# A second attention parted at the keys of the last group instead of in the middle

### What does this kernel compute?

```python
x = L0_attn_x                                              # (2, 2048, 128)
x = x + 0.5 * _L0_ffn_ref(_layernorm(x), ...)              # 8 dense experts, silu(x@Wg)*(x@Wu)@Wd
x = x + _L0_attn_ref(_layernorm(x), ...)                   # 16 heads of 8, inside a stride group of 512
x = x + 0.5 * _L0_ffn_ref(_layernorm(x), ...)              # the same dense experts again
x = x + 0.5 * _L1_ffn_ref(_layernorm(x), ...)              # mixture: top 2 of 16 experts of width 64
x = x + _L1_attn_ref(_layernorm(x), ...)                   # 8 heads of 64, one shared key and value head,
                                                           # over all 2048 keys, norms around it
x = x + 0.5 * _L1_ffn_ref(_layernorm(x), ...)              # the same mixture again
```

### What does the change do?

The parting of the second attention is moved. The first phase now takes the keys of groups 0, 1 and 2 (96 steps, 12 to a head), the second those of group 3 (32 steps, 4 to a head), in one run of 128 steps. The mixture of groups 0, 1 and 2 (instead of 0 and 1) stands beside the last group's dense experts, one round to a step, and no attention step stands there. The mixture of group 3 follows; attention steps stand beside its first and last rounds, none beside its 8 live ones. P32, PH, PL, OS, OT and AOH now lie in the room of the gate weights WG, so the first attention step waits for the last product of the dense experts. 48 of the 128 row maxima come before the attention steps, the other 80 one to a step from step 23 on. The dense experts behind the first attention all use Silu on ScalarE instead of Tanh with a further VectorE operation. The diff, cut to its core:

```diff
--- before.py
+++ after.py
@@ -77,6 +77,14 @@
         X = sb("X", [P, NT, C])
         XTH = [sb(f"XTH{i}", [P, NT * P], F16) for i in range(2)]
         XTL = [sb(f"XTL{i}", [P, NT * P], F16) for i in range(2)]
+        gates = ExitStack()
+        P32 = sb("P32", [P, 4, GT], F32, gates)
+        PH = sb("PH", [P, RP, GT], F16, gates)
+        PL = sb("PL", [P, RP, GT], F16, gates)
+        OS = sb("OS", [P, 2, TG * (2 * D1 + 1)], F32, gates)
+        OT = sb("OT", [P, 2, TG, D1], F32, gates)
+        AOH = sb("AOH", [P, GT], F16, gates)
+        gates.close()
         WG = [sb(f"WG{i}", [P, E0, F0], F16) for i in range(2)]
         WU = [sb(f"WU{i}", [P, E0, F0], F16) for i in range(2)]
         WD = [sb(f"WD{i}", [P, E0, FCH, C], F16) for i in range(2)]
@@ -160,7 +168,8 @@
...
@@ -510,55 +508,54 @@
 
 
         MOE_N = closing_at[NG - 1] + A0["lo"] + 1
-        MOE_ALONE = 2 * PAIRS
-        LEAD = 14
-        A1_STEPS, A1_LAST = 64, 83
-        order_at, n, rounds = {}, MOE_N, list(range(-3, 2 * PAIRS + 11))
-
-
-        def give(n, part, *items):
-
-            order_at.setdefault(n, ([], []))[part].extend(items)
-
-        def round_of(r):
-
-            near = [("max", 0, 4 * (r - Q_AT - 1) + i) for i in range(4)] if 0 < r - Q_AT <= H1 else []
-            return [("moe", r, 0), ("moe", r, 1)] + near + ([("query", r - Q_AT, 0)] if 0 <= r - Q_AT < H1 else [])
-
-        Q_AT = PAIRS + 10
-        while rounds[0] <= Q_AT:
-            give(n, 1, *[x for r in rounds[:2] for x in round_of(r)])
-            n, rounds = n + 1, rounds[2:]
-        for r in rounds:
-            give(n, 1, *round_of(r))
+        MOE_ALONE = NG * PAIRS
+        EARLY = 48
+        PHASES = ((0, 12), (96, 4))
+        A1_STEPS, A1_LAST = 128, 143
+        order_at, n = {}, MOE_N
+
+
+        def give(n, *items):
+
+            order_at.setdefault(n, []).extend(items)
+
+        step, early = -6, list(range(EARLY))
+        for r in range(-3, 3 * PAIRS + 11):
+            if r == 3 * PAIRS - 11:
+                n = max(n, (NG + 3) * FSTEPS + CF["lo"] + 1)
+            give(n, ("moe", r, 0))
+            if r > 3 * PAIRS:
+                give(n, *[("max", p, 0) for p in early[:3]])
+                early = early[3:]
+            give(n, ("moe", r, 1))
+            if 0 <= r - PAIRS - 10 < H1:
+                give(n, ("query", r - PAIRS - 10, 0))
             n += 1
-        step, back = -LEAD, list(range(2 * PAIRS, NG * PAIRS + 11))
-        while step < A1_STEPS + 5:
-            give(n, 0, ("att", 0, step), ("att", 0, step + 1))
-            give(n, 1, ("att", 0, step + 2))
-            if step == 13:
-                give(n, 1, ("back", 2 * PAIRS - 3, 0), ("back", 2 * PAIRS - 3, 1))
-            step += 3
+        while early:
+            give(n, *[("max", p, 0) for p in early[:3]])
+            early = early[3:]
+            if len(early) < EARLY - 36:
+                give(n, ("att", step, 0), ("att", step + 1, 0))
+                step += 2
             n += 1
-        n = max(n, FFN_N + CF["evac"] + 1)
-        for r in back:
+        while n < FFN_N + CF["lo"] + 1:
+            give(n, *[("att", step + i, 0) for i in range(3)])
+            n, step = n + 1, step + 3
+        for r in range(3 * PAIRS - 3, NG * PAIRS + 11):
             for half in range(2):
-                give(n, 1, ("back", r, half))
-                if step <= A1_STEPS + 6:
-                    give(n, 1, ("att", 0, step))
-                    step += 1
-                near = 4 * (r - NG * PAIRS - 2) + 2 * half
-                if 0 <= near < H1 * TG:
-                    give(n, 1, ("max", 1, near), ("max", 1, near + 1))
+                give(n, ("back", r, half))
+                if not 3 * PAIRS <= r < NG * PAIRS:
+                    give(n, *[("att", step + i, 0) for i in range(1 + half)])
+                    step += 1 + half
+            if r == NG * PAIRS:
+                RESUME = step
             n += 1
-        step = -LEAD
-        N_STEPS, A1_FROM = max(n, FFN_N + CF["lo"] + 1), step
-        FIRST_EXP1 = min(n for n in order_at if any(x[0] == "att" and x[2] >= 0 for x in order_at[n][0]))
-
-
-        def work(n, part):
-
-            return order_at.get(n, ((), ()))[part]
+        N_STEPS, A1_FROM = n, step
+
+
+        def work(n):
+
+            return order_at.get(n, ())
 
         def ffn_at(n):
 
...
@@ -572,7 +569,7 @@
 
         def by_silu(n):
 
-            return n <= FIRST_EXP or LAST_EXP < n < FIRST_EXP1
+            return n <= FIRST_EXP or n > LAST_EXP
 
         def tanh_steps(n):
 
...
-                        if (kind, x, y) == ("back", 2 * PAIRS, 0):
-
-                            att1_half_over(pe, att_s[1])
-                        if (kind, x, y) == ("back", 2 * PAIRS + 2, 1):
-
-                            pe.wait_ge(att_s[1]["oev"], 2 * HEADS)
-                        if (kind, x, y) == ("back", MOE_ALONE, 0):
-
-                            pe.wait_ge(s["prod"], FFN_N)
-                            pe.wait_ge(s["yt"], 2 * NG)
+                        if (kind, x, y) == ("back", 3 * PAIRS, 0):
+
+                            pe.wait_ge(att_s[1]["mx"], EARLY)
...
@@ -1011,7 +996,7 @@
 
 
         MG_BANK, MU_BANK, MY_BANK, MB_BANK = 3, 4, 5, 6
-        MOE_SPAN = dict(moe=(0, 2), back=(2, NG))
+        MOE_SPAN = dict(moe=(0, NG - 1), back=(NG - 1, NG))
         SECOND = (NG, NG + 1)
         CM = dict(evac=5, turn=6, add=6, stats=6, apply=7, tr=8, hi=8, lo=8, k=9, v=10)
         MOE_TAIL = max(CM.values()) + 1
@@ -1231,67 +1216,79 @@
 
 
 
-        W_BANK = 7
+        W_BANK, A_BANK = 5, C_BANK
         AVLAG, SPLIT_LAG = 5, 2
-        HEADS, ROUNDS, PER = H1, H1 // 2, A1_STEPS // H1
+        HEADS, ROUNDS = H1, H1 // 2
         OW = 2 * D1 + 1
         SCALE1 = float(D1) ** -0.5
-        A1 = dict(nm=-6, m_pe=-4, m_ev=-2, al=-1, sc=2, ot=14, add=15, mul=16)
-        T1 = dict(turn=26, split=27, project=30)
-
-
-
-        def max_order(ph):
-
-            return [(h, ck, i) for ck in (2 * ph, 2 * ph + 1) for h in range(HEADS) for i in range(TG)]
-
-        def far_max(k):
-
-            p, odd = divmod(k + LEAD, 2)
-            return HEADS * TG + p if 0 <= p < HEADS * TG and not odd else None
-
-        max_list = [max_order(0), max_order(1)]
+        A1 = dict(nm=(-6, -6), m_pe=(-4, -4), m_ev=(-2, -2), al=(None, -1), sc=(None, 2), ot=(18, 10),
+                  add=(None, 11), mul=(None, 12))
+        T1 = dict(turn=17, split=18, project=20)
+
+
+
+        max_list = [*[(h, ck, i) for ck in (0, 1) for h in range(4) for i in range(TG)],
+                    *[(h, 2, i) for h in range(4) for i in range(TG)],
+                    *[(h, ck, i) for h in range(4, HEADS) for ck in range(3) for i in range(TG)],
+                    *[(h, 3, i) for h in range(HEADS) for i in range(TG)]]
 
         def max_done(ph, h):
 
-            return ph * A1_STEPS + max(p for p, at in enumerate(max_list[ph]) if at[0] == h) + 1
-
-        def max_bank(ph, p):
-            if ph == 0:
-                return 3 + (p % 2 if p < HEADS * TG else 0)
-            return p % 2
-
-        def score_bank(ph, k):
-            return (2 if ph else 4) + k % 2
-
-        def out_bank(ph, w):
-            return 4 + w % 2 if ph else 6
-
-        def row_bank(ph):
-            return 6 if ph else C_BANK
-
-        def on_act(k):
-            return k % 8 != 7
-
-        def by_act_of(step):
-
-            return 7 * (step // 8) + min(step % 8 + 1, 7)
-
-        def head_at(k, what):
-
-            h, rest = divmod(k - A1[what], PER)
-            return h if rest == 0 and 0 <= h < HEADS else None
+            return max(p for p, (mh, ck, i) in enumerate(max_list) if mh == h and ck < 3 + ph) + 1
+
+        def max_at(k):
+
+            p = EARLY + k - RESUME
+            return p if EARLY <= p < len(max_list) else None
+
+        def tile_at(t):
+
+            ph = int(t >= PHASES[1][0])
+            first, per = PHASES[ph]
+            h, rest = divmod(t - first, per)
+            qh, j = divmod(rest, per // 2)
+            return ph, h, qh, j
+
+        def out_at(t):
+
+            ph, h, qh, j = tile_at(t)
+            return 2 * HEADS * ph + 2 * h + qh
+
+        last_of = {out_at(t): t for t in range(A1_STEPS)}
+        evict_of = {t + AVLAG + 1: w for w, t in last_of.items()}
+        SECOND_OUT = out_at(RESUME) + 1
+
+        def score_bank(t):
+            return t % 2
+
+        def out_bank(w):
+            return 6 if w >= SECOND_OUT and w % 2 else 2
+
+        def out_before(w):
+
+            return max([u + 1 for u in range(w) if out_bank(u) == out_bank(w)], default=0)
+
+        def on_act(t):
+            return t % 8 != 7
+
+        def by_act_of(t):
+
+            return 7 * (t // 8) + min(t % 8 + 1, 7)
+
+        def heads_at(k, what):
+
+            at = []
+            for ph, (first, per) in enumerate(PHASES):
+                if A1[what][ph] is not None:
+                    h, rest = divmod(k - first - A1[what][ph], per)
```

(228 more changed lines are left out.)

69 lines of the change are left out of this document (19 added, 50 removed).

### Where does the old version spend its time?

The page is one execution under the profiler, slowest core; times in us unless marked ns, Lnnn a source line. Parts: engine busy times, 40 slices in busy tenths (PEclk is TensorE's granted clock), DMA queues, the critical chain, the costliest instruction groups (busy, mean ns, idle before and its releaser), DMA issues.

```text
span 1141.6 us, 18022 instructions; the slowest of 8 cores (1137.7 to 1141.6 us)
## 1 busy us (share of the span) xinstructions
PE 974.9 (85%) x6094; PEld 451.2 (40%) x6094; DVE 837.2 (73%) x1452; ACT 692.5 (61%) x1204; POOL 582.8 (51%) x661
## 2 busy tenths in 40 slices
PE   5989898999899999999999988768998876777847
PEld 2434333333333343333333533323666532456722
DVE  4796688887788888887775477777876598765546
ACT  5766466666666666666667654355878642566713
POOL 4987333433433353343334554424998552477723
PEclk9999999999899999999999999999999997787757
DMA  8400100000010000000000000000000000000000
GB/s 222 132 1 2 28 1 1 25 5 1 1 28 1 1 17 12 1 2 1 1 1 1 1 1 1 1 1 1 1 1 2 1 1 0 1 2 1 1 1 9
DMA packets 20011, 14.63 MB, mean 13 GB/s; under 512 B 5040, under 2 KB 17232, under 8 KB 19920
## 3 DMA queue, kind: packets, MB, share of 16 engines
q1 hardware_dynamic: 19920, 13.48, 4.4%
HBM read 10.06 MB, written 0.26 MB: 9 GB/s over the span
## 4 chain that ended last, share of the span: by engine, by line
PE 51%; DVE 22%; issue 13%; POOL 8%; ACT 5%; DMA 1%; POOLq 0%; SPq 0%; DVEq 0%; ACTq 0%
PE PS L356 13%; PE PS L358 11%; PE PS L357 11%; DVE MX L1716 5%; PE PS L1727 4%; POOL PL L1471 3%; DVE SG L862 3%; PE PS L1692 3%; DVE H L874 2%; ACT SG L759 2%; DVE MX L1499 2%; POOL MHL L1166 1%; PE PS L1394 1%; PE PS L1330 1%; PE PS L1369 1%
## 5 line engine op out<-in xcount | busy, mean ns | idle before, releaser
L802 POOL TENSOR_TENSOR HL<-H,HH 128x512 f16<-128x512 f32 x256 | 301.1, 1178 | 383.3 <-ACT HH L766 380.8
L862 DVE SCALAR_TENSOR_TENSOR SG<-SG,PS 128x512 f32<-128x512 f32 x165 | 113.0, 685 | 74.3 <-ACT SG L759 72.7
L759 ACT ACTIVATE SG<-PS 128x512 f32<-128x512 f32 x165 | 98.6, 597 | 112.2 <-PE PS L358 110.9
L1716 DVE TENSOR_REDUCE MX<-PS 128x2 f32<-128x1024 f32 x128 | 155.7, 1217 | 13.6 <-PE PS L1698 13.6
L766 ACT CAST HH<-H 128x512 f16<-128x512 f32 x256 | 156.8, 613 | 13.8 <-DVE H L870 13.6
L1709 ACT ACTIVATE P<-PS 128x1024 f32<-128x1024 f32 x128 | 131.2, 1025 | 40.5 <-PE PS L1692 39.7
L1471 POOL TENSOR_TENSOR PL<-P,PH 128x512 f16<-128x512 f32 x112 | 132.3, 1194 | 35.1 <-ACT PH L1447 32.4
L874 DVE TENSOR_TENSOR H<-SG,PS 128x512 f32<-128x512 f32 x165 | 113.3, 687 | 5.7
L870 DVE SCALAR_TENSOR_TENSOR H<-SG,PS 128x512 f32<-128x512 f32 x91 | 62.1, 682 | 64.5 <-PE PS L358 44.0
L1442 ACT ACTIVATE P<-PS 128x512 f32<-128x512 f32 x128 | 77.9, 609 | 48.9 <-PE PS L1370 31.3
L1499 DVE TENSOR_REDUCE MX<-PS 128x1 f32<-128x512 f32 x128 | 83.5, 683 | 31.7 <-PE PS L1330 30.9
(11 more groups left out here) (265 smaller groups left out, 2031.4 us busy)
## 6 DMA issues: line engine op xcount, KB each, us to landing
WST<-in_L_ffn_Wg SPq DMA_DIRECT2D x8, 256.0 KB, 5.9
WST<-in_L_ffn_Wu SPq DMA_DIRECT2D x8, 256.0 KB, 5.5
WST<-in_L_ffn_Wd SPq DMA_DIRECT2D x8, 256.0 KB, 6.7
KR<-KQ SPq DMA_DIRECT2D x48, 32.0 KB, 1.9
QA<-KQ SPq DMA_DIRECT2D x48, 32.0 KB, 1.9
X<-in_L_attn_x SPq DMA_DIRECT2D x4, 256.0 KB, 7.5
RMD<-in_L_ffn_down_proj SPq DMA_DIRECT2D x1, 512.0 KB, 9.8
RWQ<-in_L_attn_Wq SPq DMA_DIRECT2D x1, 256.0 KB, 4.3
```

What stands on the lines that cost most here:

```text
L759: nc.scalar.activation(SG[:, n % 2, :], PS[:, ffn_bank(n, 0), :], ACT.Tanh, scale=0.5)\
L802: nc.gpsimd.tensor_tensor(HL[:, m % 4, :], H32[:, m % 4, :], HH[:, m % 4, :], ALU.subtract).then_inc(s["h"], 1)
L862: nc.vector.scalar_tensor_tensor(out=SG[:, n % 2, :], in0=SG[:, n % 2, :], scalar=1.0, in1=PS[:, ffn_bank(n, 0), :], op0=ALU.add, op1=ALU. ...
L1716: nc.vector.reduce_max(MX0[:, u % 2, i, 2 * pair:2 * pair + 2], PS[:, M0_BANK:M0_BANK + 2, :], AX.X)\
```

### How long did it take before?

| | value |
|---|---|
| median of 3 runs | 1144.63 us (1143.02 to 1247.21) |
| the profiled execution | 1143.44 us, span 1141.6 us on its slowest core |
| PE (TensorE matmul) busy | 974.9 us, 85% |
| DVE (VectorE) busy | 837.2 us, 73% |
| ACT (ScalarE) busy | 692.5 us, 61% |
| POOL (GpSimd) busy | 582.8 us, 51% |
| chain that ended last, by engine | PE 51%, DVE 22%, issue 13%, POOL 8%, ACT 5% |

### What happened to the run time?

The kernel now needs 1.5% less time.

The changed kernel takes 1126.94 us (median of 4 runs, 1126.78 to 1127.62) against 1144.77 us (median of 4, 1143.02 to 1247.21): the ratio is 0.985, 95% interval 0.9831 to 0.987. That is 1.5% less, inside a bound of 2%, and clear of the noise.

A forecast was written before the change was run, and what follows sets the result against it. Work unchanged, only which pieces share the engines; two Exps of 0.61 us set an attention step's floor. Terms 187, 40, 28, 114 and 58 sum to 427 us against 432 before, forecast 1138 us, range 1117 to 1163.

The forecast's parts named there:

- Up to the first Exp of the second attention: Dense steps 81 us, three groups' mixture 81, maxima and queries 25, together 187; then 18 more maxima before the attention steps.
- 2.2 us for a dense step: Stretch before the second attention: 37 dense steps at about 2.2 us each, 81 us in the changed kernel.
- Live rounds of group 3: Live rounds of the last group's mixture, after the first 20 attention steps: 28 us.
- a group's mixture alone: Kernel before, 890 to 980 us: two groups' mixture runs almost alone, 45 us each.
- The rest of the first phase at 1.5 us a step: Other 76 attention steps of the first phase: 1.5 us each, two Exps of 0.61 setting the floor, 114 us.
- 1.75, the rate read for the 64 steps: Second half of the attention in the kernel before: 64 steps in 112 us, 1.75 us each.
- 32 steps with a rescale at every fourth: Second phase of the attention, on the keys of group 3: 58 us.
- The sum: From 660 us to the end of the attention: 427 us after the change against 432 before.
- a group's mixture no longer alone: One group's mixture now stands beside other work: saves about 18 us.
- a lead-in: Lead-in without Exps between the attention's two halves: some 10 us saved.
- attention without dense steps: Attention no longer has dense steps beside it: gives back most of the two savings, 18 and 10 us.
- The way to the other side: Attention alone keeps 1.75 us or more, low clock lasts: 108 steps take 190 to 200 us; chance of slower 0.10.

### Why was the prediction right in direction and too small?

The main cause first. The change gained 19.5 us on the median core, and two runs part that sum. With the attention parted in the middle again and no attention step beside the last eleven mixture rounds, the kernel was back at 1141.9 us, against 1140.1 before. Parting late alone then brought it to 1132.2 us, and attention beside the last eleven mixture rounds to 1120.6 us. So the gain is these two, 9.7 and 11.6 us in this order, and the rest of the rebuilt schedule, above all a third group's mixture beside the dense experts for half of the attention, brought nothing (1.8 us the other way). The shares depend on what stands beside them: with the last rounds hidden and the row of maxima read one step earlier in both, the late parting was worth 15.4 us.

- **The forecast.** It said 1138 us, 0.6% faster. Measured were 1126.94 us, 1.5% faster. The direction holds, the size was off by a factor of more than two.
- **Up to the first Exp of the second attention: 199 us** (dense steps with three groups' mixture and 32 maxima 187, 18 further maxima 12). It took 196.9 us on the median core and 202 on the slowest. The sum held; its parts, 2.2 us for a dense step and 27 for a group's mixture beside them, were not measured apart.
- **Live rounds of group 3, the stretch with attention standing still: 28 us.** They left 20.4 us without an Exp. The prediction priced a group's mixture alone at 45 us, half of a stretch of 90. At 20.4 us for a group's live rounds, an estimate is that over half of that stretch was not live rounds but the chain behind them (additions, norms, keys and values) and the lead-in of the attention, and that chain now stands beside attention. With the last rounds bare again the stretch was 45.1 us. The prediction counted attention and rounds once only, so the hiding is in its sum, but it never named it as a saving; it is the larger of the two.
- **The rest of the first phase at 1.5 us a step: 114 us for 76 steps.** This is the step that failed, the largest misjudged term. From the 24th step to the 97th, 73 steps, the trace shows 99.8 us, 1.37 us a step. The 33 beside the mixture's last rounds took 49.4 us, 1.5 each, but where no mixture stands beside them 32 steps took 40.1 us, 1.25 each, close to the two Exps of 0.61 us. Late parting is what makes them so: parted in the middle, the same 32 steps have rescaled heads and took 51.5 us. The 1.5 was shaded down from 1.75, the rate read for the 64 steps of the kernel before in a window of 112 us. On that core their Exps fill only 99.9 us of the window, 1.6 a step, and heads were being rescaled there. With rescale, addition and division left out, that half took 86.0 us instead of 99.4 on the median core, 1.37 us a step: the rate read was that of attention with its head service and idle ends, not of attention alone.
- **32 steps with a rescale at every fourth: 58 us.** Measured 57.
- **The sum.** Its two sides were not cut alike. The 432 us of the kernel before ran to 1092 us, but its last Exp started at 1085; the 427 of the changed one count the steps up to the last Exp. Cut alike, the terms said 427 against 425, so no gain at all; that the forecast named the right direction rests on that slip more than on its terms, and is luck to that extent. Measured, the changed kernel needed 402 us on the median core to its last Exp and 407 on the slowest, so the terms were 20 to 25 us too large. The savings that the prediction named, a group's mixture no longer alone (18 us) and a lead-in (10), mostly given back by attention without dense steps, came out at nothing as a whole; the late parting, worth 9.7 us, had no term.
- **The way to the other side**, attention at 1.75 us a step or more under a longer low clock, near 1160 us. It did not come: in the changed kernel, from 910 to 1010 us, the clock was granted in full, with PE 84% busy. After a stretch of 44 us at 0.74, which the run with the last mixture rounds bare put in, the steps came at 1.2 us each and a clock of 0.99. In the kernel before, a core at 0.77 took 99.9 us for the second half and one at 0.86 took 97.2, but another at 0.85 took 99.8. The low clock there came with the waits of the rescale; without them it rose from 0.86 to 0.92.

On the clock, the rows show 1.00 (2.4 GHz all the time) from 910 to 1010 us, where PE was 84% busy, and 0.66, so 1.2 GHz for most of the time, in the last 58 us, where it was 57% busy. The Trainium skill's page "TensorE: Matmul & The Clock Gate" (Part 1) says that "the default state is throttled, and activity releases the throttle"; the trace agrees in these two stretches, and where the clock stood at 0.50 from 862 to 872 us after 16 us with PE 61% busy, and at 1.00 from 877 us on after PE had been 90% busy.

What stays open is why the late parting is worth its 10 us. It isn't fewer services, as heads are started and rescaled as often either way, and leaving out rescale, addition and division saved about the same, 13 us of the second half. What the starts of the Exps show is where the time is lost. Parted in the middle, some 5 us go ahead of step 65, where heads of 8 steps start more often than heads of 12, and 10 us in steps 81 to 96, which took 31.5 us against 21.4. Some 40 of the 80 late maxima, 0.69 us of VectorE each, stand beside rescaled heads in the middle parting and some 8 in the late one, but they can be only part of it: steps 81 to 96, with rescaled heads and maxima, took 1.97 us each, and steps 105 to 128, with the maxima over, still 1.76, against 1.25 where maxima but no rescale stand. No run moved the maxima alone. Not parted either is the use of Silu instead of Tanh in the last dense steps; whatever it gives is inside the exchange that brought nothing.

### What carries over to other kernels?

A rate for work alone must be read from rows where it is alone: an average over steps with and without a periodic service prices the service into every step. When two pieces swap neighbours, ask also which chain of small dependent operations becomes covered; here it was worth 11.6 us, where the exchange of large blocks, with all that went with it, was worth nothing. And when heads or blocks start with a value handed from one engine to another and back, try the hand-over one step earlier: with that alone this kernel fell from 1126.94 to 1115.37 us.

### What did the runs show that was not expected?

- One step of lead for a copy of 0.69 us out of PSUM, at eight head starts, was worth 7.6 us on the median core and 11.6 us on the slowest. Part of what lies beyond the median core arose ahead of the attention: in the profiled execution of the changed kernel core 2 ended its last dense product at 851.9 us and core 0 at 843.6, while with the earlier row the cores ended it between 843.0 and 847.2 us. Some 4 us of that lag stood already ahead of the changed stage (core 2 started at 649.4 us a dense product that core 0 started at 645.1), where both programs are the same; why it is there is not shown.
